# Rebuilding the end of the first stage of a fused attention and mixture-of-experts kernel: when slots are taken, who splits, and when tails and expert weights are made ready

**Trace summary.** How to read it: one execution, slowest core, us unless ns; L and a number is a source line. 1 busy time by engine, 2 the same in 40 slices (tenths; PEclk the granted TensorE clock), 3 DMA queues, 4 the chain that set the end, 5 groups by cost and what they waited for, 6 DMA issues and landing times. The chain is left out here.

```text
span 1575.7 us, 28883 instructions
## 1 busy us (share of the span) xinstructions
PE 1333.9 (85%) x8554; PEld 791.4 (50%) x8555; DVE 1047.4 (66%) x1624; ACT 868.3 (55%) x1168; POOL 784.8 (50%) x778
## 2 busy tenths in 40 slices
PE   4898884168888862799999999989999999999986
PEld 2776673168888851344444444434444444434433
DVE  5956763265555530878778888868787877877871
ACT  4444431235555530366766766666676676666664
POOL 2477878102222232157556655745754755655544
PEclk9999996579999986699999999999999999999987
DMA  5566753524444436556546547447455554654611
GB/s 183 212 235 227 250 200 124 187 88 160 148 158 151 155 111 140 200 205 221 208 164 239 195 172 249 176 157 249 177 212 192 200 216 164 248 192 159 215 36 54
DMA packets 126646, 284.67 MB, mean 181 GB/s; under 512 B 25729, under 2 KB 59649, under 8 KB 118337
## 3 DMA queue, kind: packets, MB, share of 16 engines
q1 hardware_dynamic: 108480, 230.75, 42.1%
q0 software_dynamic: 18048, 52.45, 9.5%
HBM read 152.98 MB, written 129.11 MB: 179 GB/s over the span
## 5 line engine op out<-in xcount | busy, mean ns | idle before, releaser
L1503 DVE TENSOR_REDUCE at_top<-at_ring 128x2 f32<-128x1024 f32 x512 | 621.2, 1222 | 216.5 <-PE at_ring L1637 199.1
L1463 ACT ACTIVATE at_pt<-at_ring 128x1024 f32<-128x1024 f32 x512 | 522.8, 1027 | 253.2 <-PE at_ring L1649 227.4
L1663 PE MATMUL at_ps_pv<-at_pt,at_vx 128*32 128x512 f32 x2048 | 277.7, 615 | 4.3 <-ACT at_pt L1463 4.2
L1649 PE MATMUL at_ring<-at_stack 58*128 58x512 f32 x1024 | 256.4, 498 | 21.7 <-DMA at_stack<-at_top_turned 9.5
L1637 PE MATMUL at_ring<-at_stack 56*128 56x512 f32 x1024 | 223.9, 433 | 48.0 <-DMA at_stack<-scratch_stack 28.2
L1649 PEld LDWEIGHTS at_ring<-at_stack 58*128 58x128 f32 x1024 | 96.4, 185 | 298.1 <-issue 223.6
L1355 POOL DMA_INDIRECT at_yg<-scratch_y,at_stage x128 | 125.6, 981 | 200.6 <-ACT at_pt L1463 180.0
L803 POOL DMA_DIRECT2D scratch_y<-ex_y x72 | 52.4, 728 | 218.5 <-ACT ex_y L841 214.7
L284 POOL DMA_INDIRECT scratch_xs<-fr_xn,fr_slot x128 | 126.4, 988 | 48.7 <-issue 35.9
L1637 PEld LDWEIGHTS at_ring<-at_stack 56*128 56x128 f32 x1024 | 100.1, 192 | 81.8 <-ACT at_pt L1463 37.4
L1325 POOL CAST at_qk_part<-at_qk_raw 128x512 fp32r<-128x512 f32 x64 | 39.2, 613 | 152.6 <-ACT at_qk_raw L1435 125.7
(11 more groups left out here) (203 smaller groups left out, 2426.5 us busy)
## 6 DMA issues: line engine op xcount, KB each, us to landing
at_stack<-scratch_stack SPq DMA_DIRECT2D x64, 1024.0 KB
scratch_stack<-at_qk_part SPq DMA_DIRECT2D x192, 256.0 KB, 2.5
ex_xg<-scratch_xs SPq DMA_DIRECT2D x144, 128.0 KB, 2.1
scratch_y<-ex_y POOLq DMA_DIRECT2D x72, 256.0 KB, 2.9
fr_x_in<-in_x SPq DMA_DIRECT2D x16, 512.0 KB
scratch_xp<-fr_xh SPq DMA_DIRECT2D x16, 512.0 KB
scratch_xp<-fr_xl SPq DMA_DIRECT2D x16, 512.0 KB
scratch_part<-fr_part SPq DMA_DIRECT2D x16, 512.0 KB
```

The lines of the kernel that those rows point to most:

```text
L1463: nc.scalar.activation(pt[t][:, 2 * pair:2 * pair + 2, :], st_slot(c, j)[:], ACT.Exp, scale=float(HD) ** -0.5).then_inc(exp_ready, 1)
L1503: v.tensor_reduce(cols[:, :, TB * pair + t], slot[0][:], AX, ALU.max).then_inc(s_max, 1)
L1649: last = nc.tensor.matmul(slot[:, half, :], stack[1][r][rows, pl, t * P:(t + 1) * P], stack[0][r][rows, pl, :], start=True, stop=True)
L1663: last = nc.tensor.matmul(ps_pv[2 * HD * g:2 * HD * (g + 1), :], vx[c][:, t, G * q + g, :], pt[t][:, g, :], start=(t == 0), stop=(t == TB ...
```

**Old kernel.**

| what | value |
|---|---|
| time, median of 3 runs | 1575.19 us (1572.26 to 1579.06) |
| the profiled execution's own time | 1577.34 us |
| its span, first to last instruction | 1575.7 us |
| PE busy | 1333.9 us (85%) |
| DVE busy | 1047.4 us (66%) |
| ACT busy | 868.3 us (55%) |
| POOL busy | 784.8 us (50%) |
| front, to the first instruction of the experts | 305.58 us |

**Computes.**

```
xn = _layernorm(x)
x  = x + attn(xn, qkv_w, proj_w, proj_b) + ffn(xn, Wr, Wg, Wu, Wd, Sg, Su, Sd)
...
# ffn: a shared expert and 16 routed ones, the 2 likeliest per token
shared = silu(xf @ Sg) * (xf @ Su) @ Sd
probs  = softmax(xf @ Wr);  topk_p, topk_i = top_k(probs, 2)
routed = sum over e of (silu(xf @ wg_e) * (xf @ wu_e) @ wd_e) * weight_e(token)
# attn: means of q and k over blocks of 64 tokens choose which key blocks a query block sees
c = mean_block(q) . mean_block(k);  mask = (c >= its largest) | diagonal
```

**Modification.**

- `slots(g)` moves from step 2g+2 to step 2g+1, the step of its `ranks` (the last group: step 14), and `ranks` move up in PE's step, ahead of the shared expert's second product. POOL's `scatter(b)` moves from step b+2 to step b+1.
- `low_h` goes to DVE for odd batches and for the last four; POOL keeps it for b = 0, 2, 4, 6, 8, 10.
- The zero fills become `fill_tails`, which SP does in step 15, ahead of its stores of the last two batches' shared output; the numbers that it needs are written in step 14, right behind the last `slots`.
- Expert weights are loaded in steps 0 to 11 instead of 0 to 15. Their split moves into the front: ACT casts `ex_w` in four chunks at the ends of its steps 13 to 16 and `ex_wd` in steps 15 and 16, into SBUF that held `x_in`, `xh`, `xl` and `xn` of batches already done; DVE subtracts in steps 14 and 15 and after the list.
- `qkv_wT` and `proj_wT` are loaded in SP's step 2.
- `pack` and the tokens' weights move out of the front into DVE's steps 4 to 12 of the expert stage, a piece per step; the exponentials move to ACT's step 6. DVE's first 16 steps there are written out.
- In the expert stage PE no longer waits for weights or for `qkv`; the products c move from ahead of step 0 to ahead of step 2; and in every step the transposes of x stand ahead of the register word of the experts instead of behind it.

The diff, cut to its core:

```diff
+        w_at, wd_at, tile = keep["ex_w_hi_at"], keep["ex_wd_hi_at"], 4 * KD * N
+        x_in = [over(f"x_in{i}", [P, TB, D], F32, w_at + tile * i) for i in range(2)]
+        xn = [over(f"xn{i}", [P, TB, D], F32, wd_at + tile * i) for i in range(4)]
+        xn += [sb(f"xn{i}", [P, TB, D]) for i in range(4, XN)]
...
+        xh = [over(f"xh{i}", [P, KD, N], F32R, w_at + tile * (2 + 2 * i)) for i in range(XP)]
+        xl = [over(f"xl{i}", [P, KD, N], F32R, w_at + tile * (3 + 2 * i)) for i in range(XP)]
...
+
+        def pool_splits(b):
+
+            return b % 2 == 0 and b < B - 4
+
+        CHUNK = E // 4
+        CHUNK_OF = {B - 3: 0, **{b + 1: 1 + b % XP for b in range(B - 3, B)}}
...
+                                 w[e].rearrange("(k p) f -> p k f", p=P)).then_inc(ex_here[e // CHUNK], 16)
+                sp.dma_start(keep["ex_wd_raw"][:, e], dram["Wd"][e]).then_inc(ex_here[e // CHUNK], 16)
...
+            def fill_tails():
+
+                sp.wait_ge(zero_rows, 1)
+                for e in range(E):
+                    row = sp.value_load(zero_row[0:1, e:e + 1], min_val=0, max_val=(e + 1) * sh.STRIDE - P)
+                    count = sh.FILL + 1 if e == E - 1 else 1
+                    sp.dma_start(dram["xs"][bass.ds(row, count * P), :].rearrange("(p k) d -> p k d", k=count),
+                                 zeros[:].unsqueeze(1).broadcast_to([P, count, D])).then_inc(zeroed, 16)
...
+                for e in range(E):
+                    if e * (B - 4) // E == s:
+                        load_expert(e)
+                if s == 2:
+                    sp.dma_start(keep["qkv_raw"][:], dram["qkv_wT"].rearrange("(k p) d -> p k d", p=P)).then_inc(at_here, 16)
+                    sp.dma_start(keep["proj_raw"][:], dram["proj_wT"].rearrange("(k p) d -> p k d", p=P)).then_inc(at_here, 16)
                 if runs(s + 2):
                     store_x(s + 2)
+                if s == B - 1:
+                    fill_tails()
                 if runs(s - 1):
                     store_part(s - 1)
 
...
             sp.wait_ge(zeroed, 16 * E)
-            sp.wait_ge(ex_here, 48 * E)
+            sp.wait_ge(at_here, 32)
...
-                if runs(s - 1):
+                if runs(s - 1) and pool_splits(s - 1):
                     low_h(s - 1)
                 if runs(s + 4):
                     root(s + 4)
-                if s < B - 1 and runs(s - 2):
-                    scatter(s - 2)
-                elif s == B - 1:
-                    scatter(B - 3)
-                    scatter(B - 2)
-            scatter(B - 1)
+                if runs(s - 1):
+                    scatter(s - 1)
...
+            def high_w(c, b):
+
+                act.wait_ge(ex_here[c], 48 * CHUNK)
+                if c == 0:
+
+                    act.wait_ge(xn_ready, B)
+                else:
+                    act.wait_ge(gu_in_psum, b + 1)
+                    act.wait_ge(x_stored[b % XP], 32 * (b // XP + 1))
+                experts = slice(CHUNK * c, CHUNK * (c + 1))
+                nc.scalar.copy(keep["ex_w_hi"][:, experts].rearrange("p e k f -> p (e k f)"),
+                               keep["ex_w_raw"][:, experts].rearrange("p e k f -> p (e k f)")).then_inc(ex_high, 1)
+
+            def high_wd(c):
+
+                for i in range(4):
+                    act.wait_ge(scattered[i], 16 * 2 * TB * (B // XN))
+                experts = slice(CHUNK * c, CHUNK * (c + 1))
+                nc.scalar.copy(keep["ex_wd_hi"][:, experts], keep["ex_wd_raw"][:, experts]).then_inc(exd_high, 1)
...
+                if s in CHUNK_OF:
+                    high_w(CHUNK_OF[s], s - 1)
+                if s == B - 1:
+                    for c in range(2):
+                        high_wd(CHUNK_OF[B - 3 + c])
+                if s == B:
+                    for c in range(2):
+                        high_wd(CHUNK_OF[B - 1 + c])
...
+            def low_h(b):
+                dve.wait_ge(hh_ready, b + 1)
+                if b >= 2:
+
+                    dve.wait_ge(out_in_psum, 2 * (b - 1))
+                v.tensor_tensor(hl[b % 2][:], hid[:], f32(hh[b % 2][:]), ALU.subtract).then_inc(hl_ready, 1)
+
+            def low_w(c, n):
+
+                experts = slice(CHUNK * c, CHUNK * (c + 1))
+                dve.wait_ge(ex_high, n + 1)
+                v.tensor_tensor(keep["ex_w"][:, experts].rearrange("p e k f -> p (e k f)"),
+                                keep["ex_w_raw"][:, experts].rearrange("p e k f -> p (e k f)"),
+                                f32(keep["ex_w_hi"][:, experts]).rearrange("p e k f -> p (e k f)"), ALU.subtract)
+
+            def low_wd(c, n):
+
+                experts = slice(CHUNK * c, CHUNK * (c + 1))
+                dve.wait_ge(exd_high, n + 1)
+                v.tensor_tensor(keep["ex_wd"][:, experts], keep["ex_wd_raw"][:, experts], f32(keep["ex_wd_hi"][:, experts]),
+                                ALU.subtract)
+
...
                 elif runs(s + 4):
                     stats(s + 4)
+                if runs(s - 1) and not pool_splits(s - 1):
+                    low_h(s - 1)
...
-                if s >= 2 and s % 2 == 0 and s // 2 - 1 < GROUPS - 1:
-                    slots(s // 2 - 1)
-                if s == B - 1:
-                    slots(GROUPS - 1)
-                    list_tiles()
+                for g in range(GROUPS):
+                    if count_step(g) == s:
+                        slots(g)
+                if s == B - 2:
+                    v.tensor_copy(zero_row[:], ps_count[0:1]).then_inc(zero_rows, 1)
                 if runs(s):
                     hidden(s)
                 if runs(s) and s % 2 == 0 and s < B - 2:
                     select(s // 2)
+                if s == B - 2:
+                    list_tiles()
+                    low_w(CHUNK_OF[B - 3], 0)
+                if s == B - 1:
+                    low_w(CHUNK_OF[B - 2], 1)
             take_list()
-            by_tile = [x[:].rearrange("p f n -> p (f n)")[:, 0:NT * E].rearrange("p (t e) -> p t e", e=E) for x in (gs, th, hid)]
-            do(v.tensor_tensor(below2[:], top[1][:], top[0][:], ALU.subtract))
-            v.tensor_tensor(by_tile[0], logit[:],
-                            top[0][:].unsqueeze(2).broadcast_to([P, NT, E]), ALU.subtract).then_inc(below_ready, 1)
-            do(v.tensor_scalar(small["edge"][:], iota_e[:], float(sh.STRIDE), float(sh.STRIDE), ALU.mult, ALU.add))
-            dve.wait_ge(hl_ready, B)
-            for j in range(2):
-                pack(j, by_tile[2])
-            dve.wait_ge(exp_ready, 1)
-            do(v.tensor_reduce(total[:], by_tile[1], AX, ALU.add))
-            do(v.reciprocal(keep["weight"][:, 0, :], total[:]))
-            do(v.tensor_tensor(keep["weight"][:, 1, :], keep["weight"][:, 0, :], exp2[:], ALU.mult))
+            low_w(CHUNK_OF[B - 1], 2)
+            for n in range(4):
+                low_wd(CHUNK_OF[B - 3 + n], n)
+            low_w(CHUNK_OF[B], 3)
...
-                if b >= 4 and b % 2 == 0:
-
-                    pe.wait_ge(rank_taken, b // 2 - 1)
+                if b >= 3 and b % 2 == 1:
+
+                    pe.wait_ge(rank_taken, b // 2)
...
+                for g in range(GROUPS):
+                    if count_step(g) == s:
+
+                        pe.wait_ge(l_ready, min(s + 2, B))
+                        ranks(g)
+                        if g == GROUPS - 1:
+                            nc.tensor.matmul(ps_count, ones[:], carry[GROUPS % 2][:], start=True,
+                                             stop=True).then_inc(count_in_psum, 1)
                 if runs(s - 1):
                     down(s - 1, 0)
                 if runs(s + 2):
                     router(s + 2)
                 if runs(s - 1):
                     down(s - 1, 1)
-                for g in range(GROUPS):
-                    if count_step(g) == s:
-                        if runs(s + 2):
-
-                            pe.wait_ge(lT_ready, s + 3)
-                        ranks(g)
-                        if g == GROUPS - 1:
-                            nc.tensor.matmul(ps_count, ones[:], carry[GROUPS % 2][:], start=True,
-                                             stop=True).then_inc(count_in_psum, 1)
                 if runs(s + 2):
                     logits(s + 2)
...
 
             for p in range(8):
                 step(p, p % 4)
-            act.wait_ge(qkv_here, 16)
-            act.wait_ge(at_here, 16)
+                if p == 6:
+                    act.wait_ge(below_ready, 1)
+                    nc.scalar.activation(by_e[1][:], by_e[0][:], ACT.Exp)
...
-            for c in range(CHUNKS):
-                experts = slice(c * WC, (c + 1) * WC)
-                dve.wait_ge(w_high, c + 1)
-                nc.vector.tensor_tensor(w_part[1][:, experts].rearrange("p e k f -> p (e k f)"),
-                                        keep["ex_w_raw"][:, experts].rearrange("p e k f -> p (e k f)"),
```

(54 more changed lines are left out.)

92 lines of the change are left out of this document (35 added, 57 removed).

**Effect.** The edit saved 2.4% of the run time.

| | before | after |
|---|---|---|
| median of 4 runs each, us | 1576.43 (1572.26 to 1579.06) | 1538.43 (1532.78 to 1540.72) |
| ratio to the kernel before | 1 | 0.9756, 95% interval 0.9721 to 0.9791 |
| profiled execution, us (span) | 1577.34 (1575.7) | 1537.64 (1536.0) |
| front, to the first instruction of the experts | 305.58 | 286.32 |
| from there to the first gate product | 25.63 | 8.15 |

The account below looks back on a forecast made before the run. POOL's scatters were taken to pace the front, with PE close behind. Front -49.2, experts' head -14.5, token weights +1 and loads +1 gave -61.7 us from the profiled 1577.34, hence a median of 1514; range 1498 to 1545.

Parts of the forecast that it names:

- First scatter: Front: POOL's first scatter, with ranks and slots a step earlier, starts at 55.2 us, 9.2 earlier.
- Pairs: Front, batches 0 to 9: five pairs take 26.0 us each, bounds 25.1 and 27.4; scatter(10) starts at 185.2.
- a sign that `slots` sets the pace: Front: pairs that keep 27 us or more would show the forecast wrong, with PE or slots setting the pace.
- Tail, wait for `slots(6)`: Front's end, before batch 12's scatters: POOL waits 4 us for slots(6), bounds 0 and 8.
- Tail, DVE beside scatters: Front's end: DVE's subtractions with two SBUF inputs beside scatters cost 4 us, bounds 0 and 12.
- Fills and split: Front's end: SP's fills end the stage no earlier than 250; casts and subtractions hide behind scatters: cost nothing.
- a rival at 20 us, 1534: Front: DVE's moved low parts and weight subtractions block POOL, or late releases end near the same time: +20, 1534; chance 0.14.
- another, 1538: Front's end: DVE's step 14 comes so late that fills start only as scatters end, at 254; 1538; chance 0.03.
- Landing and leaving the block, 2 us: Front's end: landing and leaving the block after the last scatter take 2 us, 1 to 3.
- Head: Start of the expert stage: first gate product after 7.5 us instead of 25.63; with means products paid later, -14.5.
- Word and transposes: Expert loop: transposes ahead of the register word change 0 us, bounds -21 and +19; idle time moves ahead of gate products.
- Weights of tokens, loads: Expert stage's token weights in DVE's steps: +1 us (0 to 5); front's extra loads: +1 (0 to 5).

Follow-up runs that it names:

- e2: Changed kernel with POOL making the low part of the hidden values for all 16 batches again, DVE for none: 1549.87 us, ratio 0.9754.
- e3: Changed kernel with PE reading the experts' register word ahead of the transposes of x again: 1576.39 us.
- e10: Changed kernel with two small memsets on POOL ahead of every fourth scatter of the last five batches: ratio 0.9717 (0.9668 to 0.9767).
- e4: Changed kernel with POOL holding back the rows of the last four batches until PE's last second product: 1569.64 us.
- e8: Changed kernel with the split of the expert weights back at the start of the expert stage, block means behind it: 1575.48 us.
- e11: Changed kernel with one small memset on POOL ahead of every fourth scatter of the last five batches: median 1527.50 us, ratio 0.967.

**Why the prediction held, and where it was off.**

The direction and most of the parts were right. The time lies inside the range only because the range was drawn around the rivals, up to about 1540: the front alone was to gain 49.2 us, 30 at the least, and gained 19.3.

- *First scatter:* 52.39 (55.2). Right, 2.8 us early.
- *Pairs:* 133.5 us for five, 26.7 each (26.0, bounds 25.1 and 27.4). Three took 25.5 and two 28.4 to 28.5, with waits of 2.4 and 2.7 us for `slots`. e2 shows 1.9 of POOL's 2.35 us for a low part saved. That the profiled execution kept this pace is in part luck: with the same front e3 and e10 took 30.7 per pair, by the forecast's own words a sign that `slots` sets the pace.
- *Tail, wait for `slots(6)`:* 11.80 (4, bounds 0 and 8). Wrong: the ACT copy ahead of it, of 205.21, got PE's event 6.3 us late (PE's product ended at 198.96).
- *Tail, DVE beside scatters:* eight scatters from 84 us on were stretched to 1.30 to 2.28 us, 5 us over 0.96 each in all, 3.2 of them in the tail (the forecast had 2 + 4; the 0.4 per pair behind the 2 is worked out nowhere). The scatter of 236.72 lost 1.3 us to a subtraction that lay over 1.4 us of it. This agrees with the Trainium skill, page "SBUF — State Buffer", section "Who interferes with whom", that VectorE with two SBUF inputs contends with a GpSimd instruction that reads SBUF; it does not agree with the page's inference that tensor_tensor doesn't hold up descriptor generation. Paid by every moved instruction it would have cost 26 us; most of the subtractions stood behind the scatters.
- *Fills and split, "cost nothing in the sum":* this is the step that failed. It let POOL's last scatter, at 254, end the front, with SP and DVE done by then. POOL's last scatter ended at 261, SP's fills started at 245.6 (224), took 29.9 instead of 18.2, and DVE ended at 282.2. The forecast looked at what stands behind the fills on SP, and not at what stands ahead of them: batch 13's store, issued at 243.4 behind a copy that had waited for a late event (DVE had written its number at 231.3). e4 shows the cause: without scatters beside it the same chain ends 70.9 us after scatter(10), about where the forecast's scatters would have ended (69), and with them 88 to 100. The forecast knew of the late releases and named them in a rival at 20 us, 1534, and the late fills in another, 1538; of the first the late releases came true and not its 26 us of blocking, of the second the late fills. 0.17 was too little for the two. That the second's 1538 is the measured time is luck: its front was to end at 280, the measured one ended 6 us later, with 7 less behind. The forecast had not asked what, in the kernel before, let the events out. POOL's own other work, which the change removes where the scatters are densest, is the likely answer (e2 and e8 to e11); no run took it out of the kernel before.
- *Slips in the working:* behind the list stand two subtractions of 2.29 and four of 1.22, 9.5 us, not three and four, 11.8. The upper bounds of the front's terms add up to 276.4, not 275.4. The profile lists scatters and fills on two DMA queues (software and hardware), so they share the 16 engines and not the queues. None of these changes the 1514.
- *Landing and leaving the block, 2 us:* no row of the kernel before showed it, and here it is hidden behind SP. Where POOL was last it took 7.2 to 7.7 us from its last scatter's end (e4, e11).
- *Head:* 8.15 us to the first gate product (7.5), right.
- *Word and transposes:* 0 forecast, about -6 measured (e3): the idle time moved ahead of the gate products, as forecast, but a quarter of it went (26.4 us before both groups, 19.7 after).
- *Weights of tokens, loads:* no kernel took them apart. Together with the rest behind the front they leave 7 us less than forecast, most of which the reordering explains: e3's loop, without it, takes 239.5 us from the first gate product to the last transposes, 4.7 more than before the change, where the forecast had 3.6 for the means products and 1 for the weights.

**What to carry to other kernels.**

When work is taken off an engine that only issues transfers, ask what its pauses were good for: here short pauses of POOL let PE's events through, and with scatters alone on POOL the tail became no shorter (92.6 to 106.4 us, 89.9 with POOL's low parts back in it, 85.4 with breaks). A wait that the profile calls "remote" is to be laid beside what every other engine does at that moment, and tested by taking that away, not by lengthening a wait. Where three engines end a stage within some us of each other, the gain of speeding up one is the distance to the next, so forecast each one's end, under the load of the others.

**What was not expected of the hardware.**

- PE's events were up to 20 us late beside POOL's scatters (product ended at 258.36, taken at 278.63 in e8), and SP's first five fills took 2.8 us each instead of 1.05. With a stop of POOL of 0.55 us at every fourth scatter (e11) both are gone from the tail. By what way POOL's scatters hold them, and how some events get through without a stop, stays open.
- POOL's program ends with a drain of 5.29 us: 7.2 us pass between its last scatter's end and the next stage in e4.
- The same front takes 26.4 to 30.7 us per pair from run to run (e11, e3). The slower pairs wait longer for `slots` (e3), but why one run falls into that pace was not settled.
